# Layer-norm statistics on ScalarE, magnitudes in PSUM, one product per tile and a new order in an attention and FP4 feed-forward kernel

**Profile.** One profiled execution on the slowest core, in us unless ns is written; L12 is line 12 of the kernel. 1 busy time (PEld: TensorE's weight loads), 2 busy tenths in 40 slices (PEclk: granted clock), 3 DMA queues, 4 the chain that ended last, 5 costly groups with the idle time before them and its releaser, 6 DMA issues.

```text
span 123.8 us, 1821 instructions; the slowest of 8 cores (121.2 to 123.8 us)
## 1 busy us (share of the span) xinstructions
PE 87.5 (71%) x552; PEld 56.6 (46%) x552; DVE 105.7 (85%) x262; ACT 59.8 (48%) x97; POOL 57.2 (46%) x74
## 2 busy tenths in 40 slices
PE   0153336929879736978169974867989899979991
PEld 0143206707756622433123553324475557858870
DVE  0627799699999995999999499999999999999831
ACT  4003089440483779852152476813756337745530
POOL 6072769937152448342500039754735675570100
PEclk9999999999999999999955999999999999999999
DMA  3799980000000000000000000000000000202031
GB/s 79 183 290 281 299 307 23 0 0 3 0 0 5 0 0 0 3 0 0 0 0 0 0 3 5 3 0 0 0 0 0 0 5 0 93 0 85 0 127 42
DMA packets 2969, 5.68 MB, mean 46 GB/s; under 512 B 336, under 2 KB 720, under 8 KB 2960
## 3 DMA queue, kind: packets, MB, share of 16 engines
q1 hardware_dynamic: 2960, 5.57, 14.5%
HBM read 4.52 MB, written 1.05 MB: 45 GB/s over the span
## 4 chain that ended last, share of the span: by engine, by line
DVE 47%; PE 21%; issue 15%; DMA 8%; SPq 2%; ACT 2%; POOL 1%; DVEq 0%
DMA w_v<-w_dn_dram 8%; PE gu_ps L1421 8%; DVE h_hl L1017 6%; DVE ln_stats L724 3%; DVE gu_hl L840 3%; DVE h L947 3%; DVE x L886 3%; DVE h_scale L954 3%; DVE h_grid L1009 3%; DVE h L1001 3%; PE down_ps L1444 2%; PE att_ps L1444 2%; DVE ln_shift L739 2%; ACT zT L601 2%; DVE w_v L820 2%
## 5 line engine op out<-in xcount | busy, mean ns | idle before, releaser
L1421 PE MATMUL gu_ps<-wgu,zT 128*128 128x512 f16 (+1 forms) x144 | 34.3, 395 | 4.9 <-DVE h L947 3.8
L1421 PEld LDWEIGHTS gu_ps<-wgu,zT 128*128 128x128 f16 x144 | 14.5, 105 | 22.9 <-issue 10.0
L417 POOL TENSOR_TENSOR h<-h,h_inv 128x704 f32<-128x704 f32 x7 | 11.7, 1675 | 23.0 <-DVE h_inv L963 23.0
L611 ACT ACTIVATE silu<-gu_ps,gu_exp 128x256 f32<-128x256 f32 (+1 forms) x16 | 8.7, 553 | 16.4 <-PE gu_ps L1421 16.4
L404 POOL TENSOR_TENSOR w_v<-w_v,w_inv 128x1024 f32<-128x1024 f32 (+2 forms) x5 | 11.0, 2200 | 9.3 <-DVE w_inv L769 9.3
L625 ACT ACTIVATE hT<-hT_ps 128x640 f16<-128x640 f16 (+1 forms) x16 | 11.5, 752 | 7.0 <-PE hT_ps L1432 7.0
L398 POOL TENSOR_TENSOR ln_rstd<-ln_vareps,minus_half 128x2 f32<-128x2 f32 x8 | 7.7, 968 | 9.5 <-DVE ln_vareps L734 9.4
L1444 PE MATMUL down_ps<-wd,hT 128*128 128x256 f16 x55 | 10.4, 274 | 0.9 <-DVE x L1025 0.9
L1312 PE MATMUL att_ps<-ctxT_c,xT_in 128*128 128x64 f32 x32 | 7.8, 426 | 3.7 <-DMA xT_in<-xT_dram 3.7
L947 DVE SCALAR_TENSOR_TENSOR h<-gu_ps,gu_exp,silu 128x256 f32<-128x256 f32 (+1 forms) x16 | 8.7, 566 | 1.9 <-ACT silu L611 1.8
L746 DVE TENSOR_REDUCE w_scale<-w_v 128x32 f32<-128x512 f32 (+3 forms) x6 | 5.5, 911 | 5.5 <-DMA w_v<-w_gu_dram 5.0
(11 more groups left out here) (131 smaller groups left out, 204.9 us busy)
## 6 DMA issues: line engine op xcount, KB each, us to landing
x_in<-x_dram SPq DMA_DIRECT2D x4, 256.0 KB, 9.6
xT_in<-xT_dram SPq DMA_DIRECT2D x4, 256.0 KB, 9.7
out_dram<-x SPq DMA_DIRECT2D x3, 256.0 KB, 2.1
w_v<-w_dn_dram SPq DMA_DIRECT2D x2, 352.0 KB, 10.2
w_v<-w_gu_dram SPq DMA_DIRECT2D x2, 256.0 KB, 3.4
w_v<-w_gu_dram SPq DMA_DIRECT2D x1, 512.0 KB, 8.0
w_v<-w_gu_dram SPq DMA_DIRECT2D x1, 384.0 KB, 9.6
out_dram<-x SPq DMA_DIRECT2D x2, 128.0 KB, 1.7
```

What stands on the lines that cost most here:

```text
L417: pool.tensor_tensor(v, v, over_h_blocks(h_inv[:, n]), ALU.mult).then_inc(h_v_ready[n], 1)
L611: act.activation(by_chunk(silu[n % 2][:])[:, c, :], gate_view()[:, c, :], ACT.Silu, scale=gu_exp[:, 0:1]).then_inc(silu_ready if part else ...
L1421: last = pe.matmul(gu_ps[:, a * P:b * P], zT[q][:, t, zh, c, :], wgu[:, wh, c, a * P:b * P], start=(i == 0), stop=(i == len(steps) - 1))
```

**Starting point.**

- time, median of 3: 124.62 us
- time of the profiled execution: 125.63 us
- its span, slowest core (all cores): 123.8 us (121.2 to 123.8)
- VectorE (DVE) busy: 105.7 us, 85%, 262 instructions
- TensorE (PE) busy: 87.5 us, 71%, 552 instructions
- ScalarE (ACT) busy: 59.8 us, 48%, 97 instructions
- GpSimd (POOL) busy: 57.2 us, 46%, 74 instructions
- chain that ended last: DVE 47%, PE 21%, issue 15%, DMA 8%
- granted TensorE clock: full but for slices 21 and 22 of 40 (about 62 to 68 us), where it is 5 tenths

**Task.**

```python
x = x + xattn(layernorm(x), ctx)          # x 16x512x256, ctx 16x64x256
x = x + ffn(layernorm(x), w_gate, w_up, w_down)   # hidden size 704

def xattn(h, v):
    return softmax(h @ v.T) @ v           # per sequence, no scaling

def fp4_quant_dequant(a):                 # blocks of 16 along the last axis
    scale = max(max(abs(block)) / 6, 1e-12)
    # nearest of 0, .5, 1, 1.5, 2, 3, 4, 6, times the sign
    return nearest(a / scale) * scale

def fp4_linear(a, w):
    return fp4_quant_dequant(a) @ fp4_quant_dequant(w).T

def ffn(z, w_gate, w_up, w_down):
    h = silu(fp4_linear(z, w_gate)) * fp4_linear(z, w_up)
    return fp4_linear(h, w_down)
```

**Patch.** The sixteen statistics and sixteen aggregations of the two layer norms leave VectorE. ScalarE now sums each tile of x and then sums the squares of (sum - 256 x); for the second norm the sum is accumulated by the attention add on VectorE. The four weight copies that VectorE did go to ScalarE, which loses its two extra steps for weight pieces 1 to 3; the adding of their rounding goes from GpSimd to VectorE. The magnitudes of the gate and up weights lie in the PSUM buffer of gate and up, those of h in two banks that the attention used: one buffer each, where there were several. Gate times up is one instruction a tile, not two, and tile n+1 waits for all of it. The down products all go to one bank. The orders of the lists on ScalarE, VectorE, GpSimd and TensorE change throughout; the DMA order does not.

```diff
-        att_ps = psum("att_ps", BANK)
-        mix_ps = psum("mix_ps", BANK)
+        mag_ps = psum("mag_ps", 2 * BANK)
+        att_ps, mix_ps = mag_ps[:, 0:BANK], mag_ps[:, BANK:2 * BANK]
...
-        w_mag = [sb(f"w_mag{k}", [P, blocks_of[k] * BLOCK]) for k in range(PIECES)]
+        w_mag = [gu_ps[:, 0:blocks_of[k] * BLOCK] if k < GU_PIECES else sb(f"w_mag{k}", [P, blocks_of[k] * BLOCK]) for k in range(PIECES)]
...
+        rows_sum = sb("rows_sum", [P, 2, PAIRS, PAIR])
+        rows_squares = sb("rows_squares", [P, 2, PAIRS, PAIR])
...
-            return mix_ps[:] if q else gu_ps[:, BANK:2 * BANK]
+            return mix_ps
 
         def zT_view(q):
-            return (mix_ps if q else down_ps)[:].bitcast(F16)
...
-        def in_att_bank(n):
-
-            return n >= 3 and n % 2 == 1
-
         def down_view(n):
-            return (att_ps if in_att_bank(n) else down_ps)[:, 0:D]
-
-        def last_in_bank(n):
-
-            return max((m for m in range(n) if in_att_bank(m) == in_att_bank(n)), default=None)
-
-
+            return down_ps[:, 0:D]
+
+        def h_mag_view():
+            return mag_ps[:, 0:F]
+
...
-        WSUM_ON_POOL = (1, 2, 3)
         WLO_ON_POOL = (1,)
-        SAVED_BY_DVE = (2, 4, 8, 10)
...
-            def w_round_up(k):
-                pool.wait_ge(w_floored_ready, WSUM_ON_POOL.index(k) + 1)
-                if k >= 1 and k - 1 not in WSUM_ON_POOL:
-                    pool.wait_ge(w_sum_ready, k)
-                pool.tensor_tensor(w_v[k][:], w_mag[k][:], w_v[k][:], ALU.add).then_inc(w_sum_ready, 1)
...
-            def w_above_floor(k):
-
-                act.wait_ge(floor_ready, 2)
-                act.wait_ge(w_mag_ready, k + 1)
-                act.activation(w_mag[k][:], w_mag[k][:], ACT.Relu, bias=floor_pair[:, 0:1]).then_inc(w_above_ready, 1)
-
-            def w_floored(k):
-                act.wait_ge(w_above_ready, WSUM_ON_POOL.index(k) + 1)
-                act.activation(w_mag[k][:], w_mag[k][:], ACT.Identity, bias=floor_pair[:, 1:2]).then_inc(w_floored_ready, 1)
...
             def w_magnitude(k):
                 act.wait_ge(w_v_ready, k + 1)
+                if k == 0:
+                    act.wait_ge(ctxT_saved, 1)
+                elif k < GU_PIECES:
+                    act.wait_ge(w_grid_ready, k)
                 act.activation(w_mag[k][:], w_v[k][:], ACT.Abs, scale=ROUNDER).then_inc(w_mag_ready, 1)
...
             def h_magnitude(n):
                 act.wait_ge(h_v_ready[n], 1)
-                if n >= 2:
-                    act.wait_ge(h_grid_ready, n - 1)
-                act.activation(h_mag[n % 2][:], h[n % 2][:], ACT.Abs, scale=ROUNDER).then_inc(h_mag_ready, 1)
+                if n == 0:
+                    act.wait_ge(x1_ready[PAIRS - 1], PAIR)
+                else:
+                    act.wait_ge(h_grid_ready, n)
...
+            def sum_x(q, t):
+                act.wait_ge(x_loaded[q], 16)
+                act.activation(z[q][:, :, t, :], by_place(x_in[q][:, t, :]), ACT.Identity,
+                               accum_out=rows_sum[:, 0, q, t:t + 1]).then_inc(x_sum_ready, 1)
+
+            def squares(which, q, t):
+
+                if which == 0:
+                    act.wait_ge(x_sum_ready, PAIR * q + t + 1)
+                else:
+                    act.wait_ge(x1_ready[q], t + 1)
+                act.activation((z_mag, z)[which][q][:, :, t, :], by_place((x_in, x1)[which][q][:, t, :]), ACT.Square, bias=rows_sum[:, which, q, t:t + 1],
+                               scale=-float(D), accum_out=rows_squares[:, which, q, t:t + 1]).then_inc(squares_ready[which], 1)
+
...
-            def moments(which, q, t):
-                src, i = (x_in if which == 0 else x1)[q], which * PAIRS + q
-                if which == 0:
-                    dve.wait_ge(x_loaded[q], 16)
-                else:
-                    dve.wait_ge(x1_ready[q], t + 1)
-                dve.bn_stats(ln_stats[i][:, t, :], src[:, t, :]).then_inc(ln_stats_ready[which], 1)
-
-            def mean_and_variance(which, q, t):
-                i = which * PAIRS + q
-                dve.wait_ge(ln_stats_ready[which], PAIR * q + t + 1)
-                dve.bn_aggr(ln_mv[i][:, t, :], ln_stats[i][:, t, :]).then_inc(ln_mv_ready[which], 1)
-
             def variance_plus_eps(which, q):
                 i = which * PAIRS + q
-                dve.wait_ge(ln_mv_ready[which], PAIR * (q + 1))
-                dve.tensor_scalar(ln_vareps[i][:], ln_mv[i][:, :, 1], LN_EPS, None, ALU.add).then_inc(ln_vareps_ready[which], 1)
+                dve.wait_ge(squares_ready[which], PAIR * (q + 1))
+                dve.tensor_scalar(ln_vareps[i][:], rows_squares[:, which, q, :], 1.0 / D ** 3, LN_EPS, ALU.mult, ALU.add).then_inc(ln_vareps_ready[which], 1)
 
             def norm_shift(q):
                 i = PAIRS + q
...
-            def save_gu(i):
-                dve.wait_ge(wT_ready, i + 1)
-                if i >= 1 and (i in SAVED_BY_DVE) != (i - 1 in SAVED_BY_DVE):
-                    dve.wait_ge(wT_saved, i)
-                _, chunks = gu_batches[i]
-                n = len(chunks) * P
-                dst = wgu[:, :, :, chunks[0] * P:chunks[0] * P + n].rearrange("p h c n -> p (h c) n")
-                src = wT_bank(i)[:, 0:2 * KC * n].rearrange("p (a n) -> p a n", n=n)
...
-                                         x_in[q][:, t, :], ALU.mult, ALU.add).then_inc(x1_ready[q], 1)
+                                         x_in[q][:, t, :], ALU.mult, ALU.add,
+                                         accum_out=rows_sum[:, 1, q, t:t + 1]).then_inc(x1_ready[q], 1)
...
-            def gate_times_up(n, part):
-                dve.wait_ge(silu_ready if part else first_silu_ready, n + 1)
+            def gate_times_up(n):
+                dve.wait_ge(silu_ready, PARTS * (n + 1))
                 if n >= 2:
                     dve.wait_ge(h_grid_ready, n - 1)
-                c = chunks_of_part(part)
-                dve.scalar_tensor_tensor(by_chunk(h[n % 2][:])[:, c, :], up_view()[:, c, :], gu_exp[:, 1:2],
-                                         by_chunk(silu[n % 2][:])[:, c, :], ALU.mult,
-                                         ALU.mult).then_inc(h_ready[n] if part else first_h_ready, 1)
+                dve.scalar_tensor_tensor(by_chunk(h[n % 2][:]), up_view(), gu_exp[:, 1:2], by_chunk(silu[n % 2][:]),
+                                         ALU.mult, ALU.mult).then_inc(h_ready[n], 1)
...
             def h_round_up(n):
                 dve.wait_ge(h_mag_ready, n + 1)
-                dve.scalar_tensor_tensor(h[n % 2][:], h_mag[n % 2][:], ROUNDER_FLOOR, h[n % 2][:], ALU.max,
+                dve.scalar_tensor_tensor(h[n % 2][:], h_mag_view(), ROUNDER_FLOOR, h[n % 2][:], ALU.max,
...
 
-                    if k == 1:
-                        pe.wait_ge(x1_ready[0], PAIR)
+                    if k == 0:
+                        pe.wait_ge(w_grid_ready, GU_PIECES)
                     if k == 2:
-                        pe.wait_ge(w_exp_ready, 1)
+                        pe.wait_ge(w_exp_ready, 2)
                     pe.wait_ge(wT_saved, 1 + max(i for i, (piece, _) in enumerate(gu_batches) if piece == k))
                 else:
-                    if k == 0:
-                        pe.wait_ge(first_h_ready, n)
-                    else:
-                        pe.wait_ge(h_ready[n - 1], 1)
+                    pe.wait_ge(h_ready[n - 1], 1)
...
             def down(n):
-                if last_in_bank(n) is not None:
-                    pe.wait_ge(rows_ready[last_in_bank(n)], 1)
-                elif in_att_bank(n):
-                    pe.wait_ge(probsT_saved, PAIRS)
+                if n == 0:
+                    pe.wait_ge(zT_saved, PAIRS)
+                else:
+                    pe.wait_ge(rows_ready[n - 1], 1)
...
...
-            moments(0, 0, 0)
-            moments(0, 0, 1)
-            mean_and_variance(0, 0, 0)
-            mean_and_variance(0, 0, 1)
-            variance_plus_eps(0, 0)
             w_block_max(1)
             w_block_scale(1)
             w_reciprocal(1)
+            variance_plus_eps(0, 0)
+            w_block_max(2)
+            score_max(0)
+            score_bias(0)
+            w_block_scale(2)
+            w_tops(0)
+            w_reciprocal(2)
+            prob_inverse(0)
+            w_top_of_matrix(0)
             w_inverse(1)
-            w_block_max(2)
+            w_inverse(2)
+            w_top_exponent(0)
+            w_round_up(0)
...
```

More of the change, by code:

```diff
@@ L91, in xattn_fp4_ffn_kernel @@
         minus_half = sb("minus_half", [P, PAIR])
-        floor_pair = sb("floor_pair", [P, 2])
         ones_row = sb("ones_row", [1, P])
@@ L184, in xattn_fp4_ffn_kernel @@
         ctx_centered, ctxT_saved = sem("ctx_centered"), sem("ctxT_saved")
[L185 to L188, removed]
+        ln_vareps_ready, ln_rstd_ready = ([sem(f"ln{i + 1}_{n}_ready") for i in range(2)] for n in ("vareps", "rstd"))
```

(320 more changed lines are left out.)

233 lines of the change are left out of this document (54 added, 179 removed).

**Forecast.** VectorE was taken to bound the kernel until about 90 us, with TensorE nearly as full in the last third. About 9.7 us less on VectorE, a third taken back, left about 6.5 us: 118.0 us, range 114.0 to 122.5.

**Effect.** Faster: a run takes 11.4% less time than it did.

The kernel takes 110.5 us (median of 4 runs, 109.91 to 111.29) against 124.66 us for the kernel before, timed beside it (median of 4), a ratio of 0.8862 with a 95% interval of 0.8799 to 0.8925: 14.2 us less. In some executions, whatever the kernel, the cores of one die run at a lower granted clock; medians include them, ratios leave them out. The slowest core's span fell from 123.8 to 108.2 us, and the spans of all cores are 106.1 to 108.2 us.

The account below looks back on a forecast made before the run.

Parts of the forecast that it names:

- What VectorE sheds by counting instructions: On VectorE: statistics, aggregations, copies and one gate-times-up instruction a tile leave, adding arrives; balance about 9.7 us less.
- The failed step: VectorE's waits on GpSimd's long instructions: some should go, as three vanish and magnitudes leave SBUF; no size given.
- The second failed step: A third of the 9.7 us taken back for waits between engines and TensorE's full end, leaving about 6.5 us.
- ScalarE's longer queue: ScalarE gains 24 passes and accumulator reads, ending near 75 us busy; each norm has a longer way through its queue.
- the single buffers: One magnitude buffer for h and one bank for down add waits between engines; no separate size.
- TensorE's full end: In the last third TensorE is busy 9.78 of 10 us, so a VectorE gain there becomes waiting for TensorE.
- its new passes: ScalarE's 24 passes for the norms, about 0.6 us each, with accumulator reads some 18 us.
- The way to the other side: ScalarE's fixed queue delays VectorE and TensorE every tile, eating 9.7 us, ending near 126 us; chance of slower 0.09.
- The statistics: Layer norms on VectorE: sixteen statistics leaving save 6.5 us, sixteen aggregations 2.7 by mean or 2.3 by busy column.

**Why the prediction was wrong.**

The forecast counted instructions and put no price on contention, that is on VectorE and GpSimd holding each other's instructions up. An instruction that is held up counts as busy all the while. In the kernel before, eight VectorE instructions took 12.0 us where the shortest of their shapes add up to 3.1 us, each beside a GpSimd instruction; after the change none is stretched.

The largest single part of the gain, and its main cause as far as the runs show, is the place of the magnitudes in the new order. With those of h and of the gate and up weights back in SBUF, and nothing else changed, the kernel took 120.3 us instead of 110.5: 9.8 us come back. A VectorE step with both inputs in SBUF and a GpSimd instruction that reads SBUF then run one after the other; with one input in PSUM they overlap. Rounding back a tile of h beside a GpSimd division takes 0.90 us, and 2.03 us with the magnitudes in SBUF.

This is not a share of the 14.2 us. The parts taken back alone (9.8, 7.3 for the statistics, 1.0 for gate times up) add up to 18.1 us, and all the old work together costs 20.6 in the new order, more than the change gained, as that order with the old work is 6.0 us slower than the kernel before. Nor is it the waiting that was in the kernel before: none of its eight stretched instructions reads these magnitudes, and its rounding steps of h took 0.88 us, as after. The place of the magnitudes is what lets the new order keep the rounding steps beside GpSimd's divisions. That the eight old waits went with the new order, and one of them with the adding that left GpSimd, is read from the traces; no run shows it alone.

The Trainium skill's page "SBUF — State Buffer" states in "Who interferes with whom" how the two meet: a VectorE instruction with two SBUF inputs contends with a GpSimd instruction that reads SBUF, and one with at most one SBUF input, outside the two-port modes, does not. The traces agree, by the 2.03 and 0.90 us above. The Trainium skill's page "PSUM — Partial Sum Buffer" states in "The four PSUM rules" that GpSimd cannot reach PSUM; by that rule the adding for weight pieces in PSUM could not stay on GpSimd. No run here shows it.

Point by point:

- Direction: faster was forecast, at 118.0 us within 114.0 to 122.5. It was faster, but at 110.5 us the time is 3.5 us below the range, and the gain of 14.2 us is over twice the forecast 6.5.
- What VectorE sheds by counting instructions, 9.7 us: by rows it is statistics and aggregations 8.6, copies 2.3 and gate times up 1.6 less, adding 3.0 and accumulator reads 0.7 more, so 8.8. This was right to a microsecond, the accumulator reads being left out. (The terms as the prediction wrote them make 9.9 us, or 10.3 with the aggregations by their mean.)
- The failed step: the prediction said that some waits on GpSimd's long instructions should go too, and put them at nothing in the sum. VectorE's busy time fell by 15.3 us, not 9.7, 6.5 us more than the 8.8 counted. In durations added up (busy time counts an overlap of two records once) it fell by 17.7 us, from 122.8 to 105.1: 9.5 by the same count, and the rest by the 8.9 us of stretching, less small growth elsewhere. It could be read from the old groups: the second product of a weight piece of 768 columns took 2.02 us where the first took 0.56, the shift of the norm 0.67 us on average for two columns a partition, and GpSimd's small product for the high scale 0.79 us on average where the fastest took 0.34.
- The second failed step: a third of the 9.7 us was taken back for ScalarE's longer queue, the single buffers and TensorE's full end. Without that the forecast would have been 114.9 us, still 4.4 over the measured time. With the old buffers of SBUF magnitudes given back the time did not move (120.44 against 120.28 us), so one buffer for h cost nothing that could be seen there. ScalarE ended at 67.1 us busy, not 75: its new passes took 0.40 to 0.50 us, not 0.6, and the read 0.19, 15.7 us in place of 18. The larger part is overlap: ScalarE's durations add up to 77.8 us, and busy time counts what two records share once.
- The way to the other side, in which ScalarE's queue holds VectorE up at every tile: it did not come. VectorE's waits for ScalarE add up to 2.5 us after the change (1.9 for silu, 0.6 for the squares) and 1.8 before.
- The statistics: with them back on VectorE the kernel took 117.8 us, 7.3 us more, and VectorE's busy time also rose by 7.3. Moving them was worth most of its 8.6 us; the forecast had marked it down.
- TensorE's full end: it was right that TensorE becomes the limit (10.00 of 10 us at 80 to 90 us, 63% of the chain), but not that this swallows the gain. VectorE finished earlier from the first tile on (48.1 us, not 55.1), and by tile 3 it was 17.6 us ahead (65.1, not 82.7), so TensorE's work moved forward with it.
- The clock, not in the prediction: before, TensorE waited 3.1 us for a stretched rounding step, the granted clock was at half (1.2 of 2.4 GHz) from 61.4 to 68.3 us, and 18 products took 6.04 us, not 3.73. After the change it stayed whole on every core in the profiled execution. With the magnitudes in SBUF it fell again on five of eight cores in the profiled execution; the slowest core there, at 0.971, has 119.5 us, and those at full clock have 115.6 to 115.7. Over four executions the cores at full clock have a median span of 115.4 us with the magnitudes in SBUF and 107.7 in PSUM. So the price of waiting is 7.7 us on a core that keeps its clock, and the other 2 us or so come through the clock.
- The order: with all the old work in the new order the kernel took 131.1 us, against 125.1 for the kernel before on the same chip. The order is no gain by itself; that it fits the new work is argued from the parts, not shown alone. The old work back costs 20.6 us over 110.5; magnitudes (9.8), statistics (7.3) and the two-part gate times up (1.0) alone make 18.1. The 2.5 us left would be the copies and the adding on GpSimd, if the parts add; neither was run alone. Nor was the new work run in the old order, so what the magnitudes in PSUM would have gained there is open: in that order the third tile is rounded up ahead of the second being rounded back, which a single magnitude buffer for h does not allow.

**What to carry to other kernels.**

Before pricing work by its mean duration, list the instructions that take much longer than the shortest of their shape, and see which other engine was running: that time is likely contention, and it can go with a change of where an operand lies or of what runs beside it. When VectorE's two-input steps run beside GpSimd instructions, give them one input in PSUM where there is room; in this order that was worth 9.8 us, more than the 7.3 us of moving 32 VectorE instructions to ScalarE. In the old order those steps were not stretched (0.88 us), so there the traces promise less. And judge an order of instructions only together with the work it was made for.
